# A recommendation kernel of 16 tiles: a new order of all engines, and the last steps moved into smaller pieces

### What is the reference?

```python
e = stack([tbl_n[ids[:, n]] for n in range(26)], axis=1)        # gather, 26 tables
x = layer_norm(dense @ Wd.T, gd, bd)                            # 128 wide
y = layer_norm(einsum('bnd,ed->bne', e, Ws), gs, bs)            # LN 1, over e (128)
y = layer_norm(einsum('bne,pn->bep', y, Wsi), gsi, bsi)         # mix 26 -> 32, LN 2 over p (32)
T = concatenate([x[:, None, :], swapaxes(y, 1, 2)], axis=1)     # 33 rows of 128
Z = einsum('bnd,bmd->bnm', T, T)                                # pair products
out = layer_norm(Z[:, TRIL_I, TRIL_J] @ Wl.T, gl, bl)[:, :384]  # LN 3 (528 pairs -> 512)
h = relu(concatenate([out, dense], axis=1) @ W_top1 + b_top1)   # 512
h = relu(h @ W_top2 + b_top2)                                   # 256
return h @ W_top3                                               # 1
```

### Which lines change?

1. Row statistics (sum, root, reciprocal, scaling, store) are worked in three groups of features, 0 to 15, 16 to 23 and 24 to 25, instead of two halves. Gathers signal in groups of eight, and a gather waits for the group of the tile two before it to be scaled.
2. All of tile t+1's transposes and Gram products stand in iteration t (before: transposes one iteration earlier), the last of them behind the last pair products of tile t.
3. The dense layers are computed tile by tile (128 columns) instead of by two tiles (256 columns), and begin at the end of iteration t for tile t-1.
4. Pair products are copied out, stored and loaded by chunk: four stores and four loads per tile instead of two stores and one load. `T` holds two chunks instead of four.
5. All engines' programs follow a new written order.

SyncE, the diff's core (the e and z transfers):

```diff
-            def tile(i, u):
-                if exists(t - 1):
-                    z_store(t - 1, v, 1)
-                    sp.wait_ge(zs_stored[v], 32 * (i + u))
...
-                    sp.dma_start(zb[v][:, :, :],
...
-                if exists(t + 1):
-                    for h in range(2):
...
-                        sp.wait_ge(scaled, 2 * (t + 1) + h + 1)
...
-                    sp.wait_ge(es_stored[v], 32 * (i + u + 1))
...
-                if exists(t):
-                    z_store(t, u, 0)
+            def z_load(t, c):
+                sp.wait_ge(zs_stored, 16 * (4 * t + c + 1))
...
+            def e_load(s):
+                sp.wait_ge(es_stored, 48 * (s + 1))
+                if s >= 2:
+                    sp.wait_ge(mix_full, 4 * (s - 1))
+                for h in range(2):
...
+            for t in range(-1, NT):
+                s = t + 1
+                for c in range(3):
+                    if t >= 0:
+                        z_store(t, c)
+                        z_load(t, c)
+                    if c == 2 and s < NT:
+                        e_store(s, 0)
+                if s < NT:
+                    e_store(s, 1)
+                if t >= 0:
+                    z_store(t, 3)
+                if s < NT:
+                    e_store(s, 2)
+                    e_load(s)
+                if t >= 0:
+                    z_load(t, 3)
```

GpSimd:

```diff
-                if t >= 2:
-                    pool.wait_ge(scaled, 2 * (t - 1))
                 for n in range(NS):
+                    if t >= 2 and n in (0, 16, 24):
+                        pool.wait_ge(scaled, 3 * (t - 2) + (0, 16, 24).index(n) + 1)
```

TensorE, the new order of an iteration (p is t-1, s is t+1; guards at the ends left out):

```diff
+                mix(t, 0)
+                project(t, 0)
+                mix(t, 1)
+                    mlp_second(t - 2)
+                    pairs(p)
+                z_fill(t, 0, 0)
+                project(t, 1)
+                mix(t, 2)
+                z_fill(t, 0, 1)
+                    mlp_third(t - 2)
+                    wl_product(p, WL_EARLY)
+                z_fill(t, 1, 0)
+                project(t, 2)
+                mix(t, 3)
+                z_fill(t, 1, 1)
+                    ln1_transpose(s, 0)
+                    ln1_transpose(s, 1)
+                    wl_product(p, WL_LATE)
+                    ln1_gram(s, 0)
+                    ln1_gram(s, 1)
+                z_fill(t, 2, 0)
+                project(t, 3)
+                z_fill(t, 2, 1)
+                    ln1_transpose(s, 2)
+                    ln1_gram(s, 2)
+                z_fill(t, 3, 0)
+                z_fill(t, 3, 1)
+                    ln1_transpose(s, 3)
+                    z_transpose(p)
+                    ln1_gram(s, 3)
+                    mlp_dense(p)
+                    mlp_first(p)
```

VectorE, the end of an iteration:

```diff
+                    ln1_product(s, 0)
+                    ln1_product(s, 1)
+                    ln1_variance(s, 0)
+                    ln3_statistics(p)
+                sum_squares(t, 3, 0)
+                sum_squares(t, 3, 1)
+                    ln1_scale(s, 0)
+                normalize(t, 3, 0)
+                normalize(t, 3, 1)
+                    ln3_rows(p)
+                    ln1_product(s, 2)
+                    ln1_variance(s, 1)
+                    ln1_scale(s, 1)
+                    ln1_product(s, 3)
+                    ln1_variance(s, 2)
+                    ln1_scale(s, 2)
```

More of the change, by code:

```diff
@@ L198, in build @@
         consts_chain = sem("consts_chain")
[L201 to L205, removed]
+        gathered = [[sem(f"gathered{v}_{q}") for q in range(4)] for v in range(2)]
         tr_full = sem("tr_full")
@@ L209, in build @@
         ege_ready = sem("ege_ready")
+        sum1_ready = sem("sum1_ready")
         var1_ready = sem("var1_ready")
         sd1_ready = sem("sd1_ready")
+        rstd1_ready = sem("rstd1_ready")
         scaled = sem("scaled")
-        es_stored = [sem(f"es_stored{v}") for v in range(2)]
+        es_stored = sem("es_stored")
         en_loaded = [[sem(f"en_loaded{v}_{h}") for h in range(2)] for v in range(2)]
@@ L225, in build @@
         zs_ready = sem("zs_ready")
-        zs_stored = [sem(f"zs_stored{v}") for v in range(2)]
+        zs_stored = sem("zs_stored")
         zb_loaded = [sem(f"zb_loaded{v}") for v in range(2)]
@@ L248, in build @@
         block = ctx.enter_context(nc.Block())
[L250 to L270, removed]
         def rects(v, size):
@@ L381, in _, with z_store @@
-            tiles(sp, tile)
-            sp.wait_ge(y_ready, NT // 2)
-            sp.dma_start(y_out.rearrange("b o -> o b"), y_sb[:, :]).then_inc(y_stored, 16)
+            def z_store(t, c):
+                groups = slice(GC * c, GC * (c + 1))
+                sp.wait_ge(zs_ready, 4 * t + c + 1)
+                sp.dma_start(z_dram[t].rearrange("g j p q -> (j p) g q")[:, groups, :],
+                             zs[t % 2][:, groups, :]).then_inc(zs_stored, 16)
+            def z_load(t, c):
+                sp.wait_ge(zs_stored, 16 * (4 * t + c + 1))
+                if c == 0 and t >= 2:
+                    sp.wait_ge(cz_dve, 7 * (t - 1))
+                    sp.wait_ge(cz_act, 2 * (t - 1))
+                rows = slice(32 * c, 32 * (c + 1))
+                sp.dma_start(zb[t % 2][rows, :, :], z_dram[t].rearrange("g j p q -> (g j) p q")[rows, :, :])\
+                    .then_inc(zb_loaded[t % 2], 16)
@@ new lines, in e_store @@
+            def e_store(s, g):
+                a, b = group(g)
+                sp.wait_ge(scaled, 3 * s + g + 1)
+                sp.dma_start(e_dram[s].rearrange("(b n) d -> b n d", n=NS)[:, a:b, :], es_sb[:, a:b, :])\
+                    .then_inc(es_stored, 16)
+            def e_load(s):
[3 more added lines that the diff above has]
+                for h in range(2):
+                    half = slice(G // 2 * h, G // 2 * (h + 1))
+                    sp.dma_start(en_sb[s % 2][:, half, :],
+                                 e_dram[s].rearrange("(g k) d -> k g d", k=JN)[:, half, :])\
+                        .then_inc(en_loaded[s % 2][h], 16)
@@ L779, in _, with ln1_transpose @@
-            tiles(pe, tile, late)
+            def ln1_transpose(s, q):
+                v = s % 2
+                a, n = quarter(q)
+                pe.wait_ge(gathered[v][q], 16 * min(8, NS - 8 * q) * (s // 2 + 1))
+                if q < 2:
+                    if s == 0:
+                        pe.wait_ge(x_scaled, XC)
+                        pe.wait_ge(prep_dve, 4)
+                    elif s >= 2:
+                        pe.wait_ge(xt_rest, s - 1)
+                        pe.wait_ge(ege_ready, 4 * s)
+                    else:
+                        pe.wait_ge(ege_ready, 4 * s)
+                else:
+                    pe.wait_ge(ege_ready, 4 * s + q - 1)
+                for k in range(n):
+                    last = nc.tensor.transpose(pA[:, q % 2, 128 * k:128 * (k + 1)],
+                                               e_sb[v][:, 128 * (a + k):128 * (a + k + 1)], ident[:, :])
+                last.then_inc(tr_full, 1)
@@ new lines, in ln1_gram, with mix @@
+            def ln1_gram(s, q):
+                a, n = quarter(q)
+                pe.wait_ge(et_ready, 4 * s + q + 1)
+                for k in range(n):
+                    last = mm(pA[:, q % 2, 128 * k:128 * (k + 1)], eT[:, a + k, :], gram[:, :], start=True, stop=True)
+                last.then_inc(gram_full, 1)
+            def mix(t, c):
+                n = 4 * t + c
+                if c % 2 == 0:
+                    pe.wait_ge(en_loaded[t % 2][c // 2], 16 * (t // 2 + 1))
+                if n == 0:
+                    pe.wait_ge(late_dve, 3)
+                else:
+                    pe.wait_ge(m_ready, n)
+                for k in range(4):
+                    g = GC * c + 2 * k
+                    last = mm(pM[:, 128 * k:128 * (k + 1)], en_sb[t % 2][:, g:g + 2, :], mixw[:, :, :],
+                              start=True, stop=True)
+                last.then_inc(mix_full, 1)
@@ new lines, in project @@
+            def project(t, c):
+                n = 4 * t + c
+                pe.wait_ge(m_ready, n + 1)
+                for h in range(2):
+                    if n >= 1:
+                        pe.wait_ge(t_ready, 2 * n + h - 1)
+                    mm(pY[:, h, :], bias_lhs[D * h:D * (h + 1), :], bias_rhs[D * h:D * (h + 1), :],
+                       start=True, stop=False)
+                for part in range(2):
+                    cols = slice(256 * part, 256 * (part + 1))
+                    for h in range(2):
+                        rows = slice(D * h, D * (h + 1))
+                        last = mm(pY[:, h, cols], lhs[rows, :], m_sb[rows, c % 2, cols],
+                                  start=False, stop=(part == 1))
+                        if part == 1:
+                            last.then_inc(y_full, 1)
@@ new lines, in z_fill @@
+            def z_fill(t, c, h):
+                n = 4 * t + c
+                pe.wait_ge(t_ready, 2 * n + h + 1)
+                if h == 0:
```

(334 more changed lines are left out.)

723 lines of the change are left out of this document (111 added, 612 removed).

### What did one profiled run look like?

The page is one execution under the profiler, slowest core; times in us unless marked ns, Lnnn a source line. Parts: engine busy times, 40 slices in busy tenths (PEclk is TensorE's granted clock), DMA queues, the critical chain, the costliest instruction groups (busy, mean ns, idle before and its releaser), DMA issues.

```text
span 632.3 us, 17060 instructions
## 1 busy us (share of the span) xinstructions
PE 522.8 (83%) x6867; PEld 414.2 (66%) x6867; DVE 370.8 (59%) x845; ACT 283.9 (45%) x774; POOL 400.9 (63%) x425
## 2 busy tenths in 40 slices
PE   3767653849589989979899959997999699999877
PEld 3764542638377877767587738785778577867665
DVE  5533391745738676738486826684577647774510
ACT  0511141434536555535466525554455446555422
POOL 6777777777777777777777777777777774000000
PEclk9857775878879999979899969998999899999999
DMA  6716173483756778666758673869386936463310
GB/s 187 224 27 133 28 145 33 91 141 44 160 59 134 106 133 110 140 79 132 102 114 119 137 97 46 181 82 160 45 174 63 186 46 145 58 155 61 41 35 2
DMA packets 146955, 65.66 MB, mean 104 GB/s; under 512 B 131309, under 2 KB 132333, under 8 KB 146877
## 3 DMA queue, kind: packets, MB, share of 16 engines
q1 hardware_dynamic: 133566, 50.92, 40.9%
q0 software_dynamic: 13312, 13.66, 16.6%
HBM read 41.99 MB, written 22.55 MB: 102 GB/s over the span
## 4 chain that ended last, share of the span: by engine, by line
POOL 59%; issue 20%; PE 11%; DMA 7%; ACT 2%; DVE 1%; SPq 0%; ACTq 0%; DVEq 0%
POOL e_sb L406 59%; PE pW L627 3%; DMA z_dram<-zs 3%; DMA zb<-z_dram 2%; DMA e_sb<-tbl,idx_all 1%; PE pY L581 1%; PE pM L562 1%; PE pA L664 1%; PE pZ L497 1%; PE pA L522 1%; PE pA L700 1%; DMA idx_all<-ids 1%; PE pA L535 1%; PE pA L601 0%; PE pY L575 0%
## 5 line engine op out<-in xcount | busy, mean ns | idle before, releaser
L406 POOL DMA_INDIRECT e_sb<-tbl,idx_all x416 | 399.9, 961 | 129.1 <-issue 126.4
L1229 DVE TENSOR_REDUCE ssq<-sq 128x16 f32<-128x512 f32 x128 | 81.9, 681 | 52.9 <-ACT sq L926 51.0
L926 ACT ACTIVATE sq<-pY 128x512 f32<-128x512 f32 x128 | 69.5, 595 | 53.0 <-PE pY L581 53.0
L1242 DVE TENSOR_TENSOR T<-pY,rstd 128x512 f32<-128x512 f32 x128 | 88.5, 692 | 4.4
L522 PE MATMUL pA<-ident,e_sb 128*128 128x128 f32 x208 | 38.4, 335 | 56.6 <-DMA e_sb<-tbl,idx_all 56.6
L562 PE MATMUL pM<-mixw,en_sb 104*128 104x128 f32 x512 | 75.0, 293 | 2.7 <-DMA en_sb<-e_dram 2.7
L562 PEld LDWEIGHTS pM<-mixw,en_sb 104*128 104x128 f32 x512 | 68.5, 204 | 12.4 <-issue 7.5
L522 PEld LDWEIGHTS pA<-ident,e_sb 128*128 128x128 f32 x208 | 30.7, 174 | 64.3 <-DMA e_sb<-tbl,idx_all 60.9
L497 PE MATMUL pZ<-T 128*32 128x34 f32 x4096 | 60.2, 201 | 14.2 <-DVE T L1242 14.0
L581 PE MATMUL pY<-m_sb,lhs 64*128 64x256 f32 x512 | 70.7, 391 | 0.0
L497 PEld LDWEIGHTS pZ<-T 128*32 128x32 f32 x4096 | 45.7, 112 | 37.6 <-DVE T L1242 20.3
(11 more groups left out here) (162 smaller groups left out, 673.4 us busy)
## 6 DMA issues: line engine op xcount, KB each, us to landing
e_dram<-es_sb SPq DMA_DIRECT2D x32, 416.0 KB
en_sb<-e_dram SPq DMA_DIRECT2D x32, 416.0 KB
z_dram<-zs SPq DMA_DIRECT2D x32, 272.0 KB
zb<-z_dram SPq DMA_DIRECT2D x16, 544.0 KB
e_sb<-tbl,idx_all POOLq DMA_INDIRECT x416, 2.5
dt_all<-dT SPq DMA_DIRECT2D x2, 1024.0 KB, 5.3
wl<-WlT SPq DMA_DIRECT2D x1, 1024.0 KB
w<-W SPq DMA_DIRECT2D x2, 512.0 KB
```

What stands on the lines that cost most here:

```text
L406: pool.indirect_dma_start(out=e_sb[v][:, n * D:(n + 1) * D], out_offset=None, in_=tables[n], in_offset=bass.IndirectOffsetOnAxis(ap=idx_al ...
L926: nc.scalar.activation(sq[:, h, :], pY[:, h, :], ACT.Square).then_inc(sq_ready, 1)
L1229: V.tensor_reduce(ssq[:, h, :], sq[:, h, :].rearrange("e (b p) -> e b p", p=P), X, ALU.add)\
L1242: V.tensor_tensor(T[:, GC * c + h:GC * (c + 1):2, :, 0:P], pY[:, h, :].rearrange("e (k j p) -> e k j p", j=J, p=P), rstd2[:, h, :].rearran ...
```

### How fast was the old version?

| what | value |
|---|---|
| median time | 631.6 us |
| profiled execution, its span | 633.99 us, 632.3 us |
| mean granted TensorE clock | 0.908 |
| busy: PE, DVE, ACT, POOL | 522.8, 370.8, 283.9, 400.9 us |
| DMA: packets, bytes | 146955, 65.66 MB |
| gather instructions (L406) | 416, mean 961 ns |
| chain that ended last | POOL L406 59%, issue 20%, PE 11%, DMA 7% |

### What did the forecast say?

The prediction took a new ring through memory from tile to tile to bound the kernel, with a 38 us period: 57 + 570 + 25 + 27 = 679 us; it predicted 676 us, range 630 to 715.

### What happened to the run time?

The edit cost 32.2% of the run time.

| | before | after |
|---|---|---|
| median time | 631.3 us | 832.8 us |
| ratio, 95% interval | | 1.322 (1.315 to 1.328) |
| profiled span | 632.3 us | 831.1 us |
| mean granted TensorE clock | 0.908 | 0.825 |
| PE busy | 522.8 us (83%) | 594.3 us (72%) |

The mean is taken from the first mix of tile 0 (61.01) and of tile 15 (767.57): 706.56/15 = 47.1 us; before, the same two mixes stand at 57.20 and 567.78, 34.0 us per tile. 15 x 13.1 = 196 us is nearly the whole loss; start and end moved by a few microseconds.

A forecast was written before the change was run, and what follows sets the result against it.

The forecast's parts named there:

- the new ring: Between tiles: last statistics, store, load and next mix follow each other, about 14 us from last normalization to next mix.
- the last scaling and its store's issue: Between a tile's last normalization and the store: last products, sums, root and scaling, estimated at 4.5 us.
- The load: Scaled features coming back from memory: 6.0 us from the issue of the load to the mix.
- The rival, that TensorE's work covers the trip: Between tiles: TensorE's filler covers the round trip, gathers keep 32.5 us, shorter tail, about 605 us; faster given 0.17.
- the gathers would pace nothing any more: On GpSimd: the gathers, 32.5 us per tile before, are held back by the scaling and no longer pace anything.
- the four chunks need about 24 us: Inside a tile's period: the chunks take about 24 us, the earlier 26 us iteration less the moved dense layer.
- start 57: Before the loop: the first mix comes at 57 us, as before.
- 15 periods of 38: Steady loop: a tile's period becomes about 38 us against 32.5, 15 periods giving 570 us.
- last chunks 25: After the last period: 25 us for the last tile's chunks.
- tail 27: At the end: some 27 us of pair products, last layers and output.
- the z stores: In the queue: it also stands in the z stores, 6.7 us per wait; no separate term in the sum.
- The rival that fell, as far as it was tested: Dense layers on TensorE: tile by tile they cost more; the prediction said their amount hardly alters, and gave no chance.

### Why was the prediction right in its direction and wrong in its size?

**The main cause.** The kernel became slower because each tile's work turned into one serial chain of about 47 us, where the kernel before, with several tiles under way at once, took 32.5 us per tile in its steady stretch. About half of the 201 us went when two trips through memory were taken out of the way, with all work kept. With the row statistics one tile further ahead, so that their last steps, the store and the load have an iteration to finish, the kernel took 781.3 us instead of 832.8, and with the last load of pair products put ahead of the features in SyncE's queue as well, 730.1 us. Of the other half, 98.5 us, no run took away the whole. Two pieces were measured, 33.4 and 32.0 us, and both are work of other tiles that stands in front of the chain's next step; that the rest is order too is not shown.

**Right: the new ring.** The prediction said that the last statistics, a store, a load and the next mix now follow each other from every tile to the next (a ring), about 14 us from a tile's last normalization to the next mix. It was 15.1 us (469.06 to 484.16): 5.5 us to the last scaling and its store's issue (4.5 predicted), 4.3 us for the store (3.8), 5.3 us for the load. The load had been put at 6.0 us, from a row in which the mix did not wait for it. The rival, that TensorE's work covers the trip, fell: TensorE had 8.4 us of work in the gap and still waited 5.5 us for the load. That the gathers would pace nothing any more also held: GpSimd waited 167.6 us for the scaling.

**Wrong: "the four chunks need about 24 us".** They took 32.6 us, 436.51 to 469.06, and this term misses 8.6 us per tile. The 24 us came from an iteration of 26 us in the kernel before, less about 2 us for the moved dense layer, for which no row was shown. But that iteration had no row statistics in it, and TensorE was busy for 24.76 of its 26.00 us; in the new chunks TensorE is busy for 26.75 us and idle for 5.8. Three causes were then measured.
- *TensorE's filler in front of the next projection.* The pair layer waits for copies by ScalarE at the end of chunk 1's chain (the last at 451.68) and starts at 452.07, when the chunk's normalization ends (452.14). With 8 of its 9 early products left out the changed kernel took 799.4 us, 33.4 us less: of 2.2 us per tile about 2.1 came off the time. The iteration of 26 us held such products too; the term gave no time to where they stand now.
- *VectorE's statistics in front of chunk 3.* With most of the first group's product, sums and scaling left out, the kernel of 730.1 us took 698.1 us.
- *The clock behind the gap.* After 5.7 us without a matmul the granted clock was 0.50 (1.2 GHz) from 436.5 to 441.5, and the mix took 2.08 us instead of 1.16. With spare products in the idle stretches the clock rose from 0.825 to 0.928 and the time fell to 815.0 us. The Trainium skill, "TensorE: Matmul & The Clock Gate", Part 1, says that "the default state is throttled, and activity releases the throttle". The trace agrees: 0.50 behind the wait, 1.00 from 446.1 on.

**The sum by its terms.** Predicted: start 57, 15 periods of 38, last chunks 25, tail 27, together 679. Measured in the span of 831.1: 61, 15 of 47.1, 28, 35. The period gives 15 x 9.1 = 137 of the 152 us that are missing; the tail gives 8, start and last chunks together 7.

**What the prediction did not see: the second trip.** It gave the z stores one clause. In the changed kernel this trip is not on the chain shown and explains none of the 152 us; it stands right behind the first. With the statistics a tile ahead, the ring closed at once over the load of the pair products, issued at 422.62 behind a 4.15 us wait for the feature store. Putting it first gave 51.2 us. The Trainium skill, "DMA: Bandwidth & Descriptors", section "Anatomy of one DMA", says that a semaphore wait is taken on the issuing sequencer ahead of dispatch. The trace agrees: with the statistics ahead 48 of the 64 loads of pair products waited for their store, three per tile, so the fourth found its data ready, and it was issued only when the feature load had gone.

**The rival that fell, as far as it was tested.** That the dense layers cost more TensorE time tile by tile is not what the traces show: at the full clock the first top layer takes 1.95 + 2.84 = 4.8 us per tile (at 756.87 and 758.66), and before it took four pieces of 1.56 + 1.03 us for two tiles, 5.2 us per tile (such a piece at 577.21). With the dense row's products in that layer left out the changed kernel took 832.8 us, as with them; but the products that remained then ran at the low clock, 5.46 us instead of 2.84, so that run alone says little. Where the layers stand is another matter. With the trips out of the way the chain of a period holds 4.5 us of the first top layer, in front of the next mix, and the second dense layer lies on the changed kernel's chain with 2.5 us (from 443.59). No run moved either.

**What stays open.** The parts measured inside the chunks (33.4 us and 32.0 us) come from two different kernels, so they may overlap, and at least a third of the 98.5 us was not taken apart. The kernels that leave work out or add spare products were timed in one execution each; the changed kernel's four lie between 832.7 and 838.2 us. No run put the whole order of before back under the new chunks.

### What carries over to other kernels?

Before reordering a pipeline, write down, from the last step of one tile to the first of the next, every instruction and wait in program order on every engine and on the issuing queue, and add it up; a filler counts as hidden only if its own input is there before the step that it stands in front of. A store followed by a load between two steps of the chain costs, in each iteration, what other work does not cover, and taking one trip off the ring shows the next: look at the order of the queue that issues both. An iteration time borrowed from another order already contains that order's overlap. And when work is left out to price it, look whether what remains ran at the same clock.

### What did the runs show of the hardware?

In the changed kernel TensorE pays twice for the load: it waits 5.7 us in the tile shown, and then its matmuls run at half the clock (projection 1.91 us against 1.03, mix 2.07 against 1.16) until 446. A load that waits for its store holds back what stands behind it in the queue: the first feature store, whose data were scaled at 467.3, was issued at 470.49, right behind a z load (470.15) whose own store had gone out at 466.70. And cutting the pair products into chunks halved a single wait (6.7 to 3.4 us), but the sum of waits in the queue rose from 100.0 to 162.7 us.
